# A graph layer on one core: node rows gathered beside the merge of straddling nodes, a tile table stored in pieces, and a division by guess and Newton step

### What does this kernel compute?

```
w_m = (efeat @ W_msg + b_msg).reshape(E, in_f, -1)
w_a = (efeat @ W_attn + b_attn).reshape(E, in_f, -1)
h_src = feat[src][:, :, None]
e1 = w_m * h_src
e2 = w_a * h_src
seg_max = jax.ops.segment_max(e2, dst, num_segments=N)
ex = jnp.exp(e2 - seg_max[dst])
denom = jax.ops.segment_sum(ex, dst, num_segments=N)
ft = jax.ops.segment_sum(e1 * (ex / denom[dst]), dst, num_segments=N)
x = _layernorm(x + ft.sum(axis=1), axis=-1)
```

### Which lines change?

It has four parts. (1) The table is stored in three pieces, each when it is ready: `rel` first, then flags, then masks, with the reading DVE work put in that order; SP loads the records of tiles 0 and 1 ahead of the loop, and only two of the preps are stored before the first records, `PREP_FIRST` being 4 in place of 6, so that iteration t stores prep t+6 and loads the inputs of prep t+9. (2) In the last two tiles group 1 is summed in the PSUM bank `bank_t[1]`, so that PE need not wait for ACT's copy. (3) The node rows are gathered right after the record rows. The merged totals don't go back to `sums_d`: they are divided and added up themselves to 16 values each (`f_rec`), scattered to `patch_d` in DRAM by node, loaded as one block, and put in by two masks for the nodes that straddle. (4) The reciprocal on DVE gives way to a guess on ACT, exp(-ln d), and one Newton step on DVE, g(2 - d g), which is folded into the multiplication. Buffers of the tail move so that the two gathers don't overlap in memory.

The diff, cut to its core:

```diff
-PREP_FIRST = 6
+PREP_FIRST = 4
 LEAD = PREP_FIRST + 4
...
+        def sums_bank(t, g):
+
+            return bank_t[1] if t >= TILES - 2 and g == 1 else bank_sum
...
+            sp.dma_start(patch_d.rearrange("(p r) f -> p (r f)", p=NODE_P),
+                         zeros[0:NODE_P, 0:NODE_COLS * FEAT]).then_inc(patch_zeroed, 16)
...
             store_prep(0)
-            load_prep(5)
             store_prep(1)
-            load_prep(6)
 
             sp.wait_ge(entry_stored, 16 * NODE_COLS)
             sp.dma_start(table[:, :, :], chunk_d.rearrange("(t j) c -> t j c", t=TILES)).then_inc(table_landed, 16)
-            sp.wait_ge(chunk_ready, 1)
-            sp.dma_start(tab_d, c_tab[:, :]).then_inc(tab_stored, 16)
-            sp.wait_ge(chunk_ready, 2)
-            for k in range(4):
-                sp.dma_start(rectab_d[k, :].rearrange("(t r) -> t r", r=4), c_rec[:, k, :]).then_inc(rectab_stored, 16)
-            sp.wait_ge(chunk_cols, 3)
-            sp.wait_ge(tab_stored, 16)
-            for q in range(2, PREP_FIRST - 2):
-                store_prep(q)
+            sp.wait_ge(rel_ready, 1)
+            sp.dma_start(tab_d[:, 3 * WIDE:4 * WIDE], c_tab[:, 3 * WIDE:4 * WIDE]).then_inc(rel_stored, 16)
...
+                    sp.wait_ge(masks_stored, 16)
...
+                sp.wait_ge(base_copied, 1)
...
+                sp.wait_ge(rel_stored, 16)
...
+                sp.wait_ge(flags_stored, 16)
...
+            load_records(0)
+            sp.wait_ge(flags_ready, 1)
+            sp.dma_start(tab_d[:, 4 * WIDE:8 * WIDE], c_tab[:, 4 * WIDE:8 * WIDE]).then_inc(flags_stored, 16)
+            load_records(1)
+            load_flags(0)
             for t in range(FIRST, LAST + 1):
                 q = t + LEAD
                 load_prep(q + 1)
-                load_records(t + 4)
+                if t + 4 > 1:
+                    load_records(t + 4)
+                if t == -2:
+                    sp.wait_ge(masks_ready, 1)
+                    sp.dma_start(tab_d[:, 0:3 * WIDE], c_tab[:, 0:3 * WIDE]).then_inc(masks_stored, 16)
                 load_mask(t + 2)
                 store_prep(q - 2)
-                load_flags(t + 3)
+                if t + 3 > 0:
+                    load_flags(t + 3)
...
+            sp.wait_ge(r_stored, 64)
+            sp.dma_start(f_mid[0:NODE_P, :, :].rearrange("p n f -> p (n f)"),
+                         patch_d.rearrange("(p r) f -> p (r f)", p=NODE_P)).then_inc(patch_landed, 16)
...
-            last_row = pool.to_reg(CHUNKS - 1)
-            pool.wait_ge(recidx_landed, 16)
-            pool.wait_ge(r_placed, 4)
-            for a in range(4):
-                nc.gpsimd.indirect_dma_start(sums_d, bass.IndirectOffsetOnAxis(rec_idx[:, a:a + 1], 0),
-                                             r_back[0:TILES, a, :], None,
-                                             bounds_check=last_row, oob_is_err=False).then_inc(r_stored, 16)
-            pool.wait_ge(r_stored, 64)
             for j in range(NODE_COLS):
                 gather(fin[0:NODE_P, j, :], sums_d, chunk0_i[0:NODE_P, j:j + 1]).then_inc(f_loaded[j // 5], 16)
+
+            last_node = pool.to_reg(NUM_NODES - 1)
+            pool.wait_ge(patch_zeroed, 16)
+            pool.wait_ge(recidx_landed, 16)
+            pool.wait_ge(r_placed, 2)
+            for a in range(4):
+                nc.gpsimd.indirect_dma_start(patch_d, bass.IndirectOffsetOnAxis(rec_idx[:, a:a + 1], 0),
+                                             f_rec[:, a, :], None,
+                                             bounds_check=last_node, oob_is_err=False).then_inc(r_stored, 16)
...
-            act.wait_ge(chunk_cols, 3)
 
             def row_places(t):
 
                 if not tile(t):
                     return
+                act.wait_ge(chunk_cols, 2)
...
+                nc.scalar.copy(sum_rows[:, v, g, :], sums_bank(t, g)[:, :]).then_inc(sums_copied, 1)
...
+            def guess_nodes(c):
+
+                act.wait_ge(f_loaded[c], 80)
+                guess = f_guesses[0:NODE_P, c % 2, :, :, :]
+                whole = fin[0:NODE_P, 5 * c:5 * c + 5, :].rearrange("p n (i m o) -> p n i m o", m=2, o=FEAT)
+                since(act, f_used, c - 1)
+                nc.scalar.activation(guess, whole[:, :, :, 0, :], ACT.Ln).then_inc(f_log, 1)
+                act.wait_ge(f_log, c + 1)
+                nc.scalar.activation(guess, guess, ACT.Exp, scale=-1.0).then_inc(f_guess, 1)
+
+            guess_nodes(0)
+            guess_nodes(1)
+            for h in range(2):
+                act.wait_ge(r_turned, 8 * h + 8)
+                nc.scalar.activation(r_guesses[h], bank_prod[h][0:TILES, :, 0:ATT].rearrange(
+                    "p c (i o) -> p c i o", i=FEAT), ACT.Ln).then_inc(r_log, 1)
+                act.wait_ge(r_log, h + 1)
+                nc.scalar.activation(r_guesses[h], r_guesses[h], ACT.Exp, scale=-1.0).then_inc(r_guess, 1)
+            for c in range(2, 5):
+                guess_nodes(c)
+            nc.scalar.activation(f_stat[:, 3, 0:1], eps[:, :], ACT.Sqrt)
...
-                    since(pe, sums_copied, 2 * t + g)
+                    since(pe, sums_copied, 2 * t + g - 1 if t >= TILES - 1 or (t == TILES - 2 and g == 1) else 2 * t + g)
...
-            for q in range(PREP_RING):
+            for q in range(PREP_FIRST - 1):
...
+            link(V.tensor_scalar(c_base[:, :], c_blk[:, 0:WIDE:P], float(LAST_BASE), None, ALU.min))
+            V.tensor_tensor(c_tab[:, 3 * WIDE:4 * WIDE].rearrange("t (g j) -> t g j", g=GROUPS),
+                            c_blk[:, :].rearrange("t (g j) -> t g j", g=GROUPS), bc(c_base[:, :], 2, [TILES, GROUPS, P]),
+                            ALU.subtract).then_inc(rel_ready, 1)
+            v_eng.wait_ge(rel_ready, 1)
+
+
+            link(V.tensor_scalar(c_begin[:, :], filled[:, 2, :], tile_carry[:, 2:3], None, ALU.max))
             link(V.tensor_tensor(c_at[:, :], c_begin[:, :], c_group[:, :], ALU.max))
-            link(V.tensor_tensor(c_negrow[:, :], c_group[:, :], c_at[:, :], ALU.subtract))
+            V.tensor_tensor(c_negrow[:, :], c_group[:, :], c_at[:, :], ALU.subtract).then_inc(negrow_ready, 1)
+            v_eng.wait_ge(chunk_ps, 1)
+            V.tensor_copy(base_row[:, :], bank_t[0][0:GROUPS, 0:TILES]).then_inc(base_copied, 1)
...
+            flags.then_inc(flags_ready, 1)
+            v_eng.wait_ge(flags_ready, 1)
+
+
+            link(V.tensor_scalar(c_node[:, :], filled[:, 0, :], tile_carry[:, 0:1], None, ALU.max))
...
+            V.tensor_copy(c_tab[:, 2 * WIDE:3 * WIDE], c_off[:, :]).then_inc(masks_ready, 1)
...
+            cols = NODE_COLS
+            link(V.scalar_tensor_tensor(out=tmp[:, 0:cols], in0=chunk0[:, :], scalar=-1.0, in1=num_chunks[:, :],
+                                        op0=ALU.add, op1=ALU.add))
+            link(V.tensor_copy(end_i[:, 0:cols], tmp[:, 0:cols]))
+            link(V.tensor_scalar(end_i[:, 0:cols], end_i[:, 0:cols], 7, None, ALU.arith_shift_right))
+            link(V.tensor_scalar(start_i[:, 0:cols], chunk0_i[:, :], 7, None, ALU.arith_shift_right))
+            link(V.tensor_tensor(straddles[:, :], start_i[:, 0:cols], end_i[:, 0:cols], ALU.not_equal))
+            link(V.scalar_tensor_tensor(out=patch_mask[:, :], in0=straddles[:, :], scalar=-1.0, in1=has_edges[:, :],
+                                        op0=ALU.mult, op1=ALU.mult))
+            link(V.scalar_tensor_tensor(out=whole_mask[:, :], in0=straddles[:, :], scalar=1.0, in1=has_edges[:, :],
+                                        op0=ALU.subtract, op1=ALU.mult))
...
-            for c in range(4):
-                v_eng.wait_ge(r_turned, 4 * c + 4)
-                V.tensor_copy(r_back[0:TILES, c, :].rearrange("p (i m o) -> p m i o", m=2, o=FEAT),
-                              bank_prod[c // 2][0:TILES, c % 2, :].rearrange("p (m i o) -> p m i o", m=2, i=FEAT)
-                              ).then_inc(r_placed, 1)
 
 
             def sums_of(c, m):
                 return fin[0:NODE_P, 5 * c:5 * c + 5, :].rearrange("p n (i m o) -> p n i m o", m=2, o=FEAT)[:, :, :, m, :]
 
-            for c in range(5):
-                v_eng.wait_ge(f_loaded[c], 80)
-                link(V.reciprocal(sums_of(c, 0), sums_of(c, 0)))
-                link(V.tensor_tensor(sums_of(c, 1), sums_of(c, 1), sums_of(c, 0), ALU.mult))
+            def divide_nodes(c):
+                v_eng.wait_ge(f_guess, c + 1)
+                guess = f_guesses[0:NODE_P, c % 2, :, :, :]
+                link(V.tensor_tensor(sums_of(c, 0), sums_of(c, 0), guess, ALU.mult))
+                link(V.tensor_tensor(sums_of(c, 1), sums_of(c, 1), guess, ALU.mult))
+                link(V.scalar_tensor_tensor(out=sums_of(c, 1), in0=sums_of(c, 0), scalar=2.0, in1=sums_of(c, 1),
+                                            op0=ALU.subtract, op1=ALU.mult))
                 V.tensor_reduce(f_sum[0:NODE_P, 5 * c:5 * c + 5, :], sums_of(c, 1).rearrange("p n i o -> p n o i"), AX.X,
```

(25 more changed lines are left out.)

111 lines of the change are left out of this document (66 added, 45 removed).

### What does the profiler show before the change?

How to read it: one execution, slowest core, us unless ns; L and a number is a source line. 1 busy time by engine, 2 the same in 40 slices (tenths; PEclk the granted TensorE clock), 3 DMA queues, 4 the chain that set the end, 5 groups by cost and what they waited for, 6 DMA issues and landing times. The chain is left out here.

```text
span 1687.1 us, 20610 instructions
## 1 busy us (share of the span) xinstructions
PE 1308.6 (78%) x5657; PEld 675.5 (40%) x5657; DVE 1514.4 (90%) x1504; ACT 987.8 (59%) x2062; POOL 966.8 (57%) x878
## 2 busy tenths in 40 slices
PE   0002799999999999999999999999999999998300
PEld 0001444444444444444444444444444444443200
DVE  8623899999999999999999999999999999998368
ACT  1002567767767767777777677677676666664100
POOL 5777777777676767677677777676770000000170
PEclk9999899999999999999999999999999999999655
DMA  4314344444444444444444444444443223221250
GB/s 109 81 19 106 89 131 122 128 128 118 133 125 115 132 126 119 128 125 119 130 122 124 129 118 131 125 116 133 125 118 115 88 79 99 84 75 51 62 149 15
DMA packets 175870, 182.93 MB, mean 108 GB/s; under 512 B 48376, under 2 KB 131208, under 8 KB 175758
## 3 DMA queue, kind: packets, MB, share of 16 engines
q1 hardware_dynamic: 141838, 158.74, 30.0%
q0 software_dynamic: 33920, 22.89, 9.5%
HBM read 92.36 MB, written 89.41 MB: 108 GB/s over the span
## 5 line engine op out<-in xcount | busy, mean ns | idle before, releaser
L490 POOL DMA_INDIRECT split<-x_parts,edge_src x784 | 873.1, 1114 | 321.5 <-issue 221.6
L797 PE MATMUL bank_sum<-em,row_onehot 128*128 128x512 f32 x1760 | 861.6, 602 | 31.0 <-ACT sum_rows L661 31.0
L1031 DVE TENSOR_TENSOR em<-bank_prod,h_rows 128x1024 f32<-128x1024 f32 x440 | 515.7, 1213 | 41.8 <-issue 32.6
L797 PEld LDWEIGHTS bank_sum<-em,row_onehot 128*128 128x128 f32 x1760 | 307.5, 189 | 269.4 <-issue 235.2
L1049 DVE TENSOR_TENSOR em<-em 128x1024 f32<-128x1024 f32 x220 | 267.8, 1218 | 3.5 <-ACT em L620 3.5
L785 PE MATMUL bank_prod<-w_rows,partsT 100*128 100x512 bf16 x880 | 269.5, 388 | 1.5 <-DVE em L1031 1.5
L1074 DVE TENSOR_TENSOR em<-em,bank_max 128x2048 f32<-128x2048 f32 x110 | 250.7, 2279 | 3.2 <-ACT node_max L652 3.2
L661 ACT COPY sum_rows<-bank_sum 128x512 f32<-128x512 f32 x220 | 126.6, 576 | 176.6 <-PE bank_sum L797 176.6
L620 ACT ACTIVATE em<-em 128x2048 f32<-128x2048 f32 x110 | 210.5, 1913 | 1.5 <-DVE em L1074 1.4
L644 ACT COPY chunk_fwd<-bank_max 128x512 f32<-128x512 f32 x110 | 64.5, 586 | 238.0 <-PE bank_max L727 238.0
L490 POOL DMA_INDIRECT em<-sums,rec_from_i x4 | 4.0, 992 | 305.2 <-DMA sums<-sum_rows 304.3
(11 more groups left out here) (166 smaller groups left out, 1214.6 us busy)
## 6 DMA issues: line engine op xcount, KB each, us to landing
sums<-sum_rows SPq DMA_DIRECT2D x110, 512.0 KB, 3.0
rec<-split_records SPq DMA_DIRECT2D x220, 144.0 KB, 2.2
split_records<-split SPq DMA_DIRECT2D x97, 288.0 KB
mask<-tile_table SPq DMA_DIRECT2D x110, 192.0 KB, 3.3
split<-x_parts,edge_src POOLq DMA_INDIRECT x784
rel<-tile_table SPq DMA_DIRECT2D x110, 64.0 KB, 3.0
edge_feat<-in_features SPq DMA_DIRECT2D x97, 64.0 KB
flag<-tile_table SPq DMA_DIRECT2D x110, 2.0 KB
```

Source lines behind the costliest of these rows:

```text
L490: return nc.gpsimd.indirect_dma_start(out, None, src, bass.IndirectOffsetOnAxis(idx, 0))
L797: mm = nc.tensor.matmul(bank_sum[:, :], row_onehot[:, t % RING, g, :], em[:, t % RING, s * GROUPS + g, :, :, :].rearrange("p i m o -> p (i ...
L1031: V.tensor_tensor(em[:, v, 2 * j:2 * j + 2, :, :, :].rearrange("p s i m o -> p s i (m o)"), bank_prod[j % 2][:, :, :].rearrange("p s (i x) ...
```

### What were the times without the change?

| what | us |
|---|---|
| median of three runs | 1687.11 (1686.28 to 1688.92) |
| the profiled execution | 1689.2 |
| its span, first to last instruction or landing | 1687.1 |
| DVE, PE, ACT, POOL busy | 1514.4, 1308.6, 987.8, 966.8 |
| first 142.25 us: PE busy | 1.9 |
| last 69.1 us: DVE busy | 63.9 |

### What was expected?

Bounds were SP's queue in the head, the 12.57 us period in the loop and one chain in the tail. Gains of 20.5 + 2.25 + 41.9 = 64.6 off 1687.1 gave 1622.5 us, range 1614 to 1637.

### Faster or slower?

The kernel now needs 3.7% less time.

The changed kernel takes **1624.55 us** (median of four runs, 1622.71 to 1626.63) beside 1687.94 for the kernel before in the same group of runs: a ratio of 0.9626 (95% interval 0.9609 to 0.9642), a gain of 63.4. The forecast was 1622.5 with a range of 1614 to 1637. The profiled execution took 1624.55 with a span of 1622.8, so 64.3 of the span of before (1687.1) are gone, where the sum said 64.6.

What follows compares the result with a forecast made beforehand.

Steps and rivals of the forecast that it cites:

- The tail: End of the kernel: with early node gathers and guess plus Newton division, the span ends 41.9 us earlier.
- The banks: Loop's end: the last three groups of sums no longer wait for ACT's copy, 3 x 0.75, a gain of 2.25 us.
- The head: Before the loop: tile 2's flags stand behind prep 5's store, not prep 7's; tile 2 starts 20.5 us earlier.
- (a): Tail: ACT becomes the bound, each table switch costing another 1.3 us; kernel at 1633 us; chance 0.11.
- (b): Tail: POOL's gathers slow down beside DVE, all 25 at a pace of 2.26; 1637 us; chance 0.11.
- (c): Head: tile 0's late selection is not caught up, gain of 13 in place of 20.5; 1630 us; chance 0.09.
- (d): Loop: the period grows, since records are loaded sooner after their store; 1732 us at 1 us more; chance 0.02.
- (e): Tail: the patch is last, POOL's scatters queueing behind 25 gathers; 1628 us if 10 us late; chance 0.04.

Runs made afterwards that it cites:

- x_head: The changed kernel with the masks' piece stored ahead of the loop and a lead shorter by one more prep (iteration t stores prep t+5); 1620.70 us.
- u_banks: The changed kernel with all sums in one PSUM bank to the end, as before; 1628.06 us.
- u_beside: The changed kernel with the node rows gathered only after the patches have landed, so that the records are divided first; 1655.66 us.
- u_newton: The changed kernel with the reciprocal on DVE in place of guess and Newton step, for node rows and records; 1653.37 us.

### Why was the prediction right, step by step?

Put on a common clock, from POOL's first gather of record rows (1573.01 before, 1550.52 after), the steps of the tail stand like this; the prediction's times were on the old clock.

| step | predicted | measured |
|---|---|---|
| last scan ends | 21.1 | 21.0 |
| guess 0 ready | 20.9 | 21.4 |
| division of part 0 ends | 27.9 | 28.4 |
| guess 1 ready | 28.4 | 28.4 |
| records divided | 41.5 | 41.6 |
| POOL free for the scatters | 42.9 | 45.8 |
| guess 4 ready | 53.4 | 53.7 |
| last part divided | 61.9 | 61.9 |
| end of the span | 72.2 | 72.3 |

**The tail, 41.9:** 41.8. The rows of like shape were the right price: a product with a guess took 1.49, the same as the product of the earlier trace rows; a part 6.80; a guess 1.27 + 1.28 + 1.27 with gaps of 0.02. The wait of some 0.5 us fell before part 0 and not before part 1. POOL was 2.9 late, and the patch had room for it: its last scatter landed 2.4 us after its start, where 5.8 was assumed, SP began its load at 1603.79, and with the 3.0 of the earlier trace rows it was there some 5 us before DVE asked at 1612.35. One bound was off, without effect on the sum: half of a product's 1.49 is 0.75 and not 0.69.

**The banks, 2.25:** 3.0. The mechanism was right, the size was not. The term took a group's length from the chain, 3.69, but that is the length of a group that starts after a wait. Back to back the groups are 3.43 apart, since each begins before the one ahead has ended: 3 x (4.44 - 3.43) = 3.0.

**The head, 20.5:** 20.7 at the third tile's `node_max` (205.00 before, 184.32 after), of which 19.5 were left at the last tile, since the loop gave 1.2 back, 0.8 of it at the two tiles with late flags. That it comes so close to 20.5 is in part luck: in the five other kernels with this head the third `node_max` is a gain of 18.1 to 20.2. The size was right within that, the steps were not. `give_features` of tile 2 came at 155.35 and not at 153.5, because PE had waited at tile 1: the prediction saw the masks' piece in SP's queue and put the flags of tile 1 at 142; they left at 144.94, since the piece was stored at 141.04, three us later than assumed, behind the records and `rel` of tile 2. x_head, which takes away this wait and ACT's, has tile 1 3.8 earlier. So PE at tile 2 gained 18.6 (173.97 less 155.35), and not 20.5. That the term still held at the third `node_max` is due to 2.1 us that the sum did not have: between those two steps DVE stood idle for 3.9 us in the old kernel (four waits for PE and ACT) and for 0.3 in the new one, which had 1.5 us more of DVE's work in that stretch. A term that is right for a reason it did not give is only half right.

**The rivals.** (a) Tables: no; a switch costs 1.30 here. The drain of about 1380 ns that the Trainium skill states ("ScalarE: Activation LUTs", "What ACT_TABLE_LOAD costs") does not show in these rows. (b) Slow gathers: in part. Five of the 25 took longer than their 1.2 (1.43 to 2.16), and the pace was 1.63, where 1.51 was assumed and 2.26 would have been the rival's; why so few, the last section tells. (Its end of 1659 is 13.8 after 1645.2, so its time should have read 1636.3 and not 1637.) (c) Tile 0's late selection: it came at 135.87, as said, and tile 1 was what had to be caught up. (d) A longer period: 12.59 in place of 12.57, from single late flags. In SP's waits of the loop there is none for the landing of a store. (e) The patch last: no.

### What carries over to other kernels?

Where three engines take turns in a chain of single steps, two changes may be worth over three times as much together as either alone (41.8 beside 13.0 and 12.1): early data and a quick use of it belong in one edit, and are to be costed as one chain, step by step, on one clock. When a queue holds a step back, look at everything that stands in it ahead of the step and at the step before; taking away the longest wait uncovers the next one, here 3 us behind some 20. A duration read behind a wait can be too long for instructions that follow each other without one, as 3.69 was for PE's groups of sums, 3.43 apart.

### What did the runs show of the hardware?

**A gather of POOL that begins inside a DVE product waits for that product, and for no later one.** Node gathers took 1.20 us, some of them up to 2.51 (in u_banks). The twelve traces have 10,416 gathers and scatters of POOL. Of these 2406 took over 0.1 us more than usual for their kind, and 2392 of the 2406 had begun while DVE was inside a product or scan with two inputs in SBUF; the other 14, in the head beside a TENSOR_SCALAR, took 0.1 to 0.2 more. The long ones ended a fixed time after DVE's instruction: 1.06 to 1.09 us for a node gather beside the products, 1.0 beside the scans, 0.8 for a gather of the loop. The reverse holds nearly as well: of 2216 gathers and scatters (of edges, node rows and patches) that began with over 0.3 us of such an instruction to go, 2132 were held up. Two gathers of the changed kernel, POOL's row and then DVE's:

```profile
1579.40 2.16 POOL L538 DMA_INDIRECT em<-sums,chunk_i  x1 [0.31 <-issue]
...
1581.86 1.21 POOL L538 DMA_INDIRECT em<-sums,chunk_i  x1 [0.30 <-issue]
```

```profile
1580.51 1.49 DVE L1223 TENSOR_TENSOR em<-em,split 125x1280 f32<-125x1280 f32 x1
1582.04 1.49 DVE L1224 SCALAR_TENSOR_TENSOR em<-em 125x1280 f32<-125x1280 f32 x1
```

The first gather began 0.41 into the product of part 1 (1578.99 to 1580.48, shown above) and ended at 1581.56, 1.08 after it. The second began at 1581.86, 0.14 before the end of the next product, and ended 1.07 after that: nothing lost. It went on beside the third product without getting longer, and no product got longer beside a gather. The gather of the earlier trace rows, 1.96 long, ended at 722.26, which is 0.81 after the end of a product that began 0.07 before it. Beside a sum (one input) or a product that reads PSUM, gathers took their 1.20. So in the tail the first product of a row costs a gather up to its own length, and after that the two run in step, since the gathers' 1.51 from start to start is nearly the products' 1.52. That is a match of this kernel's lengths, on which the prediction had not counted. In u_beside all 25 gathers took 1.18 to 1.27, although nine of them began inside a product. The Trainium skill ("SBUF — State Buffer", "Who interferes with whom") names the pair, a DVE instruction with two SBUF inputs and a GpSimd one that reads SBUF, calls the ports they share an exclusive lock and says that the order of issue decides who blocks. Where DVE's instruction came first the rows agree; where the gather came first they show no block, since L1224 began at 1582.04, 0.18 into a gather, right behind the product ahead of it, and took its usual 1.49. A block of one instruction now and then is not a slower pace, and by these rows that is why rival (b) did not come about. No run was made for this alone; it is read from traces.

**A division on DVE.** The reciprocal of 1280 elements takes 8.15 us, 5.5 products (1.49). Guess and Newton step take three products on DVE and 3.8 us on ACT, and for the 512 elements of a half of the records 3 x 0.69 in place of 3.35 + 0.69 (u_newton).
